# Three GEMM chunks moved into the first turn between windows, a last tile in two column halves, and maxima and a LayerNorm spread out

### Which function is being tuned?

```python
scores = inputs @ key_param_tokens.T                       # [.., 4096]
g = gelu(scores, approximate=False)
attn = (g / norm(g) * sqrt(4096)) @ value_param_tokens     # [.., 1024]
x = layernorm(x + attn)
h = act_quant(x) @ weight_quant(w1).T                      # [.., 4096]
h = silu(depthwise_conv1d(h, conv_w, conv_b))
y = act_quant(h) @ weight_quant(w2).T                      # [.., 1024]
x = layernorm(x + y)
# act_quant: scale = 127 / max|row|;  weight_quant: scale = 1 / mean|w|, values -1, 0, 1
```

### What was edited?

- The load of the convolution's weights (`cwb`) waits for the last load of `v`, and is issued behind the other first loads.
- The last attention tile before the feed-forward part (`i == nA - 1`, `tt == 1`) does only the first of its eight LayerNorm steps at once; the other seven come one per chunk in the first turn. The transposition of its result moves from chunk 4 to chunk 10, the preparation of window 1's scales from chunks 25 and 26 to chunk 20.
- `m3` is split in matmuls and the rest. In the first turn the matmuls of chunks 0, 1 and 2 of window 1 are issued right behind the load of that window, ahead of the joining of the maxima.
- In the first turn the two steps due (the evacuations of the last two attention tiles) come after `finals_b`, not before it.
- In every turn the second GEMM's first 32 steps are taken as 7, 7, 7, 7, 2, 2 with the chunks, not as 8, 8, 8, 8, 0, 0. The partial maxima of the first two groups of chunks go to every other chunk (13 to 19 and 21 to 27) instead of four in a row (12 to 15 and 20 to 23).
- The last 128 tokens are computed as two halves of 512 columns, one after the other; the first half's evacuation and statistics run under the second half's matmuls, the last scaling is shared by ScalarE and VectorE, and the output goes out in two transfers.

```diff
--- before.py
+++ after.py
@@ -270,11 +270,6 @@
             in_=v_in[:, D * vc_n * c:D * vc_n * (c + 1)]),
             (), f"qv{c}", 16))
 
-    O("sync", lambda s: s.dma_start(
-        out=cwb_sb[:].rearrange("p (c k) -> p c k", c=h32),
-        in_=cwb_in.rearrange("(c p) k -> p c k", p=128)), (), "qc", 16)
-    cwb_ok = sc.cur("qc")
-
     x_ld = {}
 
     def load_x(n):
@@ -400,6 +395,7 @@
         return d8 * kc_w * (128 * ss // kc_w) + kc_w * j + (128 * ss) % kc_w
 
     pend_yq = []
+    put_off = []
     later = []
 
     def ln1(n, tt, zb, ps, banks, mm_ok, rl2_ok):
@@ -538,6 +534,13 @@
             out=yqh[:].rearrange("p (j e) -> p j e", j=d8)[:, :, 2 * b - 2:2 * b],
             in_=yqT_sc.rearrange("(j p) t -> p j t", p=128)[:, :, TA * b - 1:TA * b + 1]),
             W(yqT_st[nT * b]), "qh", 16)
+
+    def load_cwb():
+        return O("sync", lambda s: s.dma_start(
+            out=cwb_sb[:].rearrange("p (c k) -> p c k", c=h32),
+            in_=cwb_in.rearrange("(c p) k -> p c k", p=128)), W(v_ok[-1]), "qc", 16)
+
+    cwb_ok = load_cwb()
 
     def load_ffn():
 
@@ -665,7 +668,9 @@
     win = [0]
     corr_w = corr[:].rearrange("p (w c e q) -> p w c e q", w=nW, e=2, q=2)
 
-    def m3(w, c):
+    mm3_ok = {}
+
+    def m3_mm(w, c):
         bk = c % (3 if w else 2)
         lo = 512 * bk
         for j in range(d8):
@@ -675,7 +680,14 @@
                 yqTw[:, j * TA:(j + 1) * TA], start=(j == 0), stop=(j == d8 - 1)),
                 W(yq_ok[w], got["w1"][c // 16], ms_free[bk]) if j == 0 else (),
                 "pe" if j == d8 - 1 else None)
-        ok = sc.cur("pe")
+        mm3_ok[(w, c)] = sc.cur("pe")
+
+    def m3(w, c):
+        if (w, c) not in mm3_ok:
+            m3_mm(w, c)
+        ok = mm3_ok[(w, c)]
+        bk = c % (3 if w else 2)
+        lo = 512 * bk
         if c == h32 - 1:
             fr["yqTw"] = ok
         hb = c % 3
@@ -872,6 +884,48 @@
                 load_y(n + 2)
 
         return [evac, stats, aggr, norm]
+
+    def last_tile(w):
+
+        tt, n = nT - 1, nT * nW - 1
+        pr, yb = tt % 2, n % 2
+        y_ok = yl.pop(n)
+        for h in range(ndh):
+            sl = slice(dw * h, dw * (h + 1))
+            for k in range(h32):
+                O("tensor", lambda t, k=k, h=h: t.matmul(
+                    pA[:, 1024 * pr + 512 * h:1024 * pr + 512 * (h + 1)],
+                    hq[:, TA * k + 128 * tt:TA * k + 128 * (tt + 1)],
+                    W2T[:, D * k + dw * h:D * k + dw * (h + 1)],
+                    start=(k == 0), stop=(k == h32 - 1)),
+                    W(hq_ok[(w, 1, k // NG)], got["w2"], pA_free[2 * pr]) if k % NG == 0
+                    else (), "pe" if k == h32 - 1 else None)
+            O("vector", lambda v, h=h, sl=sl: v.scalar_tensor_tensor(
+                yw[yb][:, sl], pA[:, 1024 * pr + 512 * h:1024 * pr + 512 * (h + 1)],
+                rh2[w % 2][:, tt:tt + 1], yw[yb][:, sl], ALU.mult, ALU.add),
+                W(sc.cur("pe"), rh2_ok[w], y_ok), "ve")
+            O("vector", lambda v, h=h, sl=sl: v.bn_stats(
+                bst[:, 6 * h:6 * (h + 1)], yw[yb][:, sl]), W(sc.cur("ve")), "ve")
+        O("vector", lambda v: v.bn_aggr(mvb[:], bst[:]), W(sc.cur("ve")), "ve")
+        mv_ok = sc.cur("ve")
+        O("vector", lambda v: v.tensor_scalar(veb[:], mvb[:, 1:2], 1e-5, None, ALU.add),
+          W(mv_ok), "ve")
+        rs_ok = O("gpsimd", lambda g: g.tensor_tensor(
+            rsb[:], veb[:], mhalf[:, 0:1], ALU.pow), W(sc.cur("ve"), fr["rsb"]), "gp")
+        O("vector", lambda v: v.tensor_scalar(
+            nmr[:], mvb[:, 0:1], rsb[:], -1.0, ALU.mult, ALU.mult),
+            W(rs_ok, mv_ok, fr["nmr"]), "ve")
+        nm_ok = sc.cur("ve")
+        O("scalar", lambda s: s.activation(
+            yw[yb][:, 0:dw], yw[yb][:, 0:dw], AF.Identity, scale=rsb[:], bias=nmr[:]),
+            W(nm_ok, rs_ok), "ac")
+        O("vector", lambda v: v.tensor_scalar(
+            yw[yb][:, dw:D], yw[yb][:, dw:D], rsb[:], nmr[:], ALU.mult, ALU.add),
+            W(nm_ok, rs_ok), "ve")
+        for h, ok in ((1, sc.cur("ve")), (0, sc.cur("ac"))):
+            O("sync", lambda s, h=h: s.dma_start(
+                out=out_hbm[128 * n:128 * (n + 1), dw * h:dw * (h + 1)],
+                in_=yw[yb][:, dw * h:dw * (h + 1)]), W(ok), f"qo{yb}", 16)
 
     def step_due(n=1):
         for _ in range(n):
@@ -976,6 +1030,10 @@
                 wstep(8 if means else 4, True)
                 later += steps
                 continue
+            if i == nA - 1 and tt == 1:
+                steps[0]()
+                put_off.extend(steps[1:])
+                continue
             for q, step in enumerate(steps):
                 step()
                 if i > 0 and q in (2, 7):
@@ -1026,12 +1084,14 @@
                 border_scales()
         if c in (4, 7, 10, 13):
             border_corr((c - 4) // 3)
-        if c == 4:
+        if put_off:
+            put_off.pop(0)()
+        if c == 10:
             emit_yq(*pend_yq.pop(0))
-        if c == 25:
+        if c == 20:
             got["ryw"] = (got["ryw"], sc.cur("ve"))
             got["d1"] = s_prep_a(1, pm0)
-        if c == 26:
+        if c == 20:
             got["s1"] = rows_to_all(pDf[:], last["pD"], got["d1"], pm0)
             last["pD"] = got["s1"]
 
@@ -1046,10 +1106,11 @@
                 quant(w, 1, g)
                 take(mm, 8)
                 step_due()
-            while mm:
+            while len(mm) > h32:
                 take(mm, 8)
                 step_due()
             step_due(len(due))
+            last_tile(w)
             break
         w1 = w + 1
         win[0] = w1
@@ -1058,10 +1119,7 @@
         if halves:
             quant(w, 1, halves.pop(0))
         for c in range(h32):
-            if c < 4:
-                take(mm, 8)
-            elif c >= 6:
-                take(mm, 1)
+            take(mm, 7 if c < 4 else 2 if c < 6 else 1)
             m3(w1, c)
             if first:
                 for k in range(0 if c == 0 else c + 2, min(c + 3, s32)):
@@ -1074,11 +1132,12 @@
             if first:
                 handover(c)
 
-            o, q = divmod(c - 12, 8)
-            if c >= 12 and q < 4:
+
+            o, q = ((c - 13) // 8, (c - 13) % 8 // 2) if c < 28 else (2, c - 28)
+            if c >= 28 or c >= 13 and c % 2 == 1:
                 part_max(8 * o, 8, 128 * q, 128 * q + 128,
                          (pm if o else runmax) if w1 else (pm0 if o else rm0))
-            if c == 24:
+            if c == 27:
                 join_max(w1)
             if c % 2 == 1 and halves:
                 quant(w, 1, halves.pop(0))
@@ -1099,6 +1158,8 @@
             load_window(w1 + 1)
         take(mm, 7)
         if first:
+            for c in range(3):
+                m3_mm(1, c)
             copy_s(1, got["s1"])
         else:
             step_due()
@@ -1107,9 +1168,11 @@
             part_max(c, 4, 0, TA, pm if w1 else pm0)
             join_max(w1)
         max_ok = sc.cur("ve")
-        step_due(2)
+        step_due(0 if first else 2)
         take(mm, 40)
         d_ok = finals_b(w1, max_ok)
+        if first:
+            step_due(2)
         take(mm, 9)
         finals_c(w1, d_ok)
         step_due(0 if first else 2)
```

### What did one profiled run look like?

One profiled execution on the slowest core, in us unless ns is written; L12 is line 12 of the kernel. 1 busy time (PEld: TensorE's weight loads), 2 busy tenths in 40 slices (PEclk: granted clock), 3 DMA queues, 4 the chain that ended last, 5 costly groups with the idle time before them and its releaser, 6 DMA issues.

```text
span 1935.9 us, 28258 instructions; the slowest of 8 cores (1928.6 to 1935.9 us)
## 1 busy us (share of the span) xinstructions
PE 1836.5 (95%) x8836; PEld 835.3 (43%) x8836; DVE 1380.8 (71%) x2040; ACT 1036.1 (54%) x1405; POOL 578.7 (30%) x602
## 2 busy tenths in 40 slices
PE   6999999999999999999986899999999999999998
PEld 2434444444444444444432344444444434444443
DVE  2228465655857676686687888888888888888892
ACT  4426354451605225051574667949588595876951
POOL 4001110101011010100350553817447173562820
PEclk9999999999999999999997999999999999999999
DMA  9983847464555546457300111111110101101012
GB/s 141 173 198 120 223 134 188 157 165 146 141 136 156 139 139 161 147 154 209 104 23 11 55 37 73 34 44 45 44 66 23 55 34 55 55 23 66 23 45 87
DMA packets 108101, 194.88 MB, mean 101 GB/s; under 512 B 20912, under 2 KB 49584, under 8 KB 106928
## 3 DMA queue, kind: packets, MB, share of 16 engines
q1 hardware_dynamic: 90416, 125.95, 22.1%
q0 software_dynamic: 17536, 67.12, 14.7%
HBM read 167.87 MB, written 50.33 MB: 113 GB/s over the span
## 4 chain that ended last, share of the span: by engine, by line
PE 59%; DVE 14%; ACT 8%; issue 8%; another core or an unknown queue 6%; DMA 3%; POOL 3%; DVEq 0%; POOLq 0%; ACTq 0%; SPq 0%
PE pA L495 18%; PE pB L893 15%; PE pA L821 15%; PE pB L672 8%; DVE X L720 3%; ACT X L698 3%; DVE X L682 2%; ACT R L749 2%; DVE Z L754 1%; POOL R L731 1%; DMA w2T_sc<-X 1%; ACT Z L710 1%; ACT R L705 1%; DVE X L913 1%
## 5 line engine op out<-in xcount | busy, mean ns | idle before, releaser
L672 PE MATMUL pB<-xT_sb,R 128*128 128x512 bf16 x2048 | 484.1, 381 | 30.5 <-DVE X L682 30.4
L821 PE MATMUL pA<-R 128*128 128x512 fp8e4 x2048 | 481.7, 381 | 4.7 <-ACT R L810 4.7
L893 PE MATMUL pB<-xT_sb,R 128*128 128x512 bf16 x2048 | 450.2, 380 | 22.2 <-DMA R<-kT 18.1
L495 PE MATMUL pA<-R 128*128 128x512 bf16 x1984 | 444.4, 380 | 2.8 <-DMA R<-v 1.9
L731 POOL TENSOR_TENSOR R<-X,R 128x512 f32<-128x512 f32 x240 | 316.0, 1319 | 279.5 <-DVE X L720 245.4
L672 PEld LDWEIGHTS pB<-xT_sb,R 128*128 128x128 fp8e4 x2048 | 197.3, 98 | 283.0 <-issue 56.3
L893 PEld LDWEIGHTS pB<-xT_sb,R 128*128 128x128 bf16 x2048 | 197.6, 98 | 266.1 <-issue 36.7
L821 PEld LDWEIGHTS pA<-R 128*128 128x128 bf16 x2048 | 200.9, 98 | 251.9 <-issue 17.0
L901 ACT ACTIVATE R<-pB 128x512 bf16<-128x512 f32 x256 | 151.7, 592 | 292.6 <-PE pB L893 292.0
L495 PEld LDWEIGHTS pA<-R 128*128 128x128 bf16 x1984 | 193.5, 98 | 235.5 <-issue 8.6
L698 ACT ACTIVATE X<-X,cwb_sb 128x512 f32<-128x512 f32 x256 | 205.7, 803 | 103.0 <-DVE X L682 97.1
(11 more groups left out here) (97 smaller groups left out, 1067.1 us busy)
## 6 DMA issues: line engine op xcount, KB each, us to landing
X<-w1T SPq DMA_DIRECT2D x128, 256.0 KB, 4.2
X<-w2T SPq DMA_DIRECT2D x128, 256.0 KB, 3.5
Z<-x POOLq DMA_DIRECT2D x32, 512.0 KB, 4.6
y_sc<-Z POOLq DMA_DIRECT2D x32, 512.0 KB, 4.0
Z<-y_sc SPq DMA_DIRECT2D x32, 512.0 KB, 3.2
out<-Z SPq DMA_DIRECT2D x32, 512.0 KB, 2.6
xT_sb<-xT POOLq DMA_DIRECT2D x8, 1024.0 KB, 12.0
R<-kT POOLq DMA_DIRECT2D x16, 512.0 KB, 37.0
```

The lines of the kernel that those rows point to most:

```text
L495: O("tensor", lambda t: t.matmul(dst, g_sb[:, k * TA + 128 * tt:k * TA + 128 * (tt + 1)], V_sb[:, k * D + dw * h:k * D + dw * (h + 1)], st ...
L672: O("tensor", lambda t, c=c, j=j, lo=lo: t.matmul(pB[:, lo:lo + TA], W1T[:, j * H + 128 * c:j * H + 128 * (c + 1)], yqTw[:, j * TA:(j + 1) ...
L821: O("tensor", lambda t, k=k, h=h, tt=tt, pr=pr: t.matmul(pA[:, 1024 * pr + 512 * h:1024 * pr + 512 * (h + 1)], hq[:, TA * k + 128 * tt:TA ...
L893: O("tensor", lambda t, ss=ss, j=j, lo=lo: t.matmul(pB[:, lo:lo + TA], KT[:, kcol(ss, j):kcol(ss, j) + 128], xT_sb[:, j * TA:(j + 1) * TA] ...
```

### How fast was the old version?

| what | value |
|---|---|
| median of 3 runs | 1938.88 us (1938.52 to 1939.99) |
| the profiled execution: time, span of its slowest core | 1937.58 us, 1935.9 us |
| spans of the cores | 1928.6 to 1935.9 us |
| PE busy | 1836.5 us (95%) |
| DVE (VectorE) busy | 1380.8 us (71%) |
| ACT (ScalarE) busy | 1036.1 us (54%) |
| POOL (GpSimd) busy | 578.7 us (30%) |
| mean granted TensorE clock | 0.987 to 0.988 of full speed on all cores |
| PE's share of the chain that ended last | 59%; DVE 14%, ACT 8%, "issue" 8% |
| first wait of L893 for the keys by DMA | 18.1 us |

### What was expected?

TensorE was taken to bound the kernel nearly everywhere, with the change acting where it idles behind VectorE. Terms 4 + 3 + 1 + 2 + 1.9 made about 12 us, so 1927 us, range 1919 to 1934.

### Faster or slower?

Run time went down by 1.6%.

The changed kernel took 1909.25 us (median of four; the three that count in the ratio took 1903.61, 1907.95 and 1910.55) beside 1938.7 us of the kernel before on the same chip: a ratio of 0.984, 95% interval 0.9814 to 0.9865, about 31 us faster. The profiled execution took 1903.61 us and is the fastest of its kernel, so its slowest core's span, 1901.9 us (1893.2 to 1901.9 us over the cores), stands 34.0 us under the span before, more than the medians differ.

The account below looks back on a forecast made before the run.

Parts of the forecast that it names:

- The step that failed: Turns after the first: about 24 us of waits for L682 remain in 32 pieces; spreading maxima and matmuls gains 2 us.
- the early chunks: First turn: three chunks, 24 matmuls, take 5.2 us out of the next turn; counted as 3 us, VectorE being nearly full.
- The fear that they would run late and hold up the transposes: First two turns: early chunks await their load, run at lowered clock, delay transposes some 3 us; with VectorE limiting, 1943 us.
- The two evacuations off the path to the scales: First turn: each evacuation is worth 1.29 us, but they then stand before the first quantization; counted as 1 us.
- The entry into the feed-forward part: TensorE's 4.9 us wait for L682 behind a whole LayerNorm; putting off seven steps gains 4 us, clock included.
- The tail: End of kernel: half of the evacuation, statistics and scaling leave it, a gain of 1.9 us.
- The moved load of the convolution's weights: Start of kernel: may let the first keys land sooner; no row prices it, counted at nothing.

### Why was the prediction wrong?

It forecast the right way and about 12 us, less than half of the 31 us that came.

A turn is one pass of the main loop, from the transposes of one window's maxima to those of the next; turn 1 is the first of them with both GEMMs.

**The main cause.** In turns 2 to 4 of the kernel before TensorE stood idle for 3.7 to 4.0 us each, because VectorE's work came in bursts: chunks with no second-GEMM steps between them, and maxima at four chunks in a row. A chunk can only start when VectorE has scaled the one three before it, which held the same one of three PSUM banks. Evening out both (7, 7, 7, 7, 2, 2 steps in place of 8, 8, 8, 8, 0, 0, and maxima at every other chunk), with nothing else of the change, took the kernel from 1944.16 to 1916.37 us, a ratio of 0.986 or 27 of the change's 31 us; each of turns 2 to 7 fell from 117.6 to 114.0 us. TensorE's waits for a scaled chunk in these six turns (between 1160 and 1850 us) went from 23.0 us in 30 pieces to 0.3 us in one. In the whole change, putting the maxima in a row again gave back 14 us, putting the steps back to 8, 8, 8, 8, 0, 0 gave back 13 us: neither is the whole, and they add up.

**The step that failed.** The forecast counted 24 us of such waits (its own rows give 30.4 - 4.9 = 25.5) and then booked 2 us of gain for them, as spreading "evens VectorE's load without lessening it". The premise is right and the conclusion is not: VectorE's busy time in a turn stayed at 100 us (100.34 and 99.96 us), but a turn lasted 117 us, so VectorE had 17 us of slack, while TensorE (113.5 us busy of 117.3) had hardly any idle time but these waits. Work moved by a chunk fitted into VectorE's slack, and nearly each microsecond of wait that went came off the turn: 21.7 us over the six turns where 2 us had been booked. The waits were to be booked nearly in full unless VectorE was shown full over the whole turn.

**What each spread is worth** could be read from the waits of one turn only roughly. The wait behind the chunks with no second-GEMM steps between them was 1.52 us, and putting the steps back made each of turns 2 to 7 longer by 2.3 us; the waits behind the maxima were 2.19 us, and putting the maxima back cost 1.45 us. Part of a wait that goes comes back at the transposes: those waited 5.6 us for VectorE in six turns with everything spread, and 1.5 us with the maxima in a row. With the steps put back, a new wait of 0.48 us came up late in the turn.

**Turn 1** fell by 10.2 us, from 129.8 to 119.5 us. With only the two spreads it took 123.6 us, 6.2 us less. Its waits for scaled chunks were only 2.5 us of that; a wait of a transposition for VectorE's quantization fell by 1.8 us (6.1 to 4.3), that of the transposes of the maxima by 0.6 us, and TensorE was busy 1.3 us less, at a granted clock of 0.92 in place of 0.91. Over all cores the spreads gave somewhat less, 129.1 to 124.3 us by the medians. Leaving the three early chunks (the matmuls of window 1 that run ahead of the transposes of window 0) out of the change made turn 1 longer by 4.3 us, and the kernel by about 3 us, which is within the intervals. The forecast had 3 us for the early chunks, near to that. The fear that they would run late and hold up the transposes was half right: they waited 5.7 us for their window and took 8.08 us for 24 matmuls at a granted clock of 0.65, against 5.34 us for as many at a clock of 1.00, but the transposes still waited 1.50 us for VectorE behind them, so nothing was held up.

```profile
1015.01 8.08 PE L677 MATMUL pB<-xT_sb,R 128*128 128x512 bf16 x24 [5.74 <-DMA xT_sb<-yqT_sc]
1024.60 0.63 PE L779 MATMUL pD<-identf,Z 128*128 128x128 f32 x4 [1.50 <-DVE Z L773]
```

**The two evacuations off the path to the scales** were to give 1 us. From the transposes to the first matmul of the second GEMM it took 11.26 us before and 10.18 us after: 1.1 us, as forecast. Whether that reached the end of the turn stays open: with the whole change but the early chunks, and so with the evacuations moved, turn 1 was 123.8 us, with only the spreads 123.6 us (by the medians over the cores 123.8 and 124.3).

**The entry into the feed-forward part** was to give 4 us. The wait of 4.9 us went, and the stretch from 910 to 930 us has 0.8 us of idle time and a clock of 0.96. From the transposition ahead of the first chunk to the end of the first window's chunks the kernel before took 98.2 to 99.5 us over the eight cores. In the changed kernel five cores took 93.8 to 94.3 us, 3.9 to 5.8 us less than the same core before, so there the 4 us came. The other three took 96.4 to 98.9 us; the slowest core, one of them, gained 3.0 us and two lost 0.7 us. There TensorE now comes to the matmuls of the border tokens (L636) before these have landed: on the slowest core 13 us behind the transposition, where the kernel before came to them 20 us behind it on its slowest core, so the old wait had hidden that load. The new wait is 0.79 us there; with it the granted clock fell (0.72 from 926 to 932 us), and the next chunk took 3.56 us, not 1.89:

```profile
926.54 1.76 PE L636 MATMUL pB<-yqh,R 128*128 128x14 bf16 x64 [0.79 <-DMA yqh<-yqT_sc]
...
928.38 3.56 PE L677 MATMUL pB<-xT_sb,R 128*128 128x512 bf16 x8
```

In the runs that put back one part of the change each and keep the put-off LayerNorm, this wait was up to 5.1 us on a core; in the kernel before and with the two spreads alone no core has it. Another 1.8 to 1.9 us went, on every core, to a wait for the scales of window 1, whose preparation now stands at chunk 20. How much of this term reached the total stays open: in the kernel before, the cores start this stretch up to 9 us apart.

**The tail** was to give 1.9 us and gave 1.8 us (from the last transposes to the end, 75.6 to 73.8 us). The evacuation and the statistics are now of 512 columns, and the scaling runs on two engines at once. Timeline of the changed kernel's end:

```profile
1894.84 0.75 DVE L903 SCALAR_TENSOR_TENSOR Z<-pA,rh,Z 128x512 f32<-128x512 f32 x1 [5.29 <-PE pA L896]
1895.70 0.69 DVE L907 BATCH_NORM_STATS2 bst<-Z 128x6 f32<-128x512 f32 x1
...
1898.21 0.55 DVE L922 TENSOR_SCALAR Z<-Z,rsb,nmr 128x512 f32<-128x512 f32 x1
1898.26 0.81 ACT L919 ACTIVATE Z<-Z,nmr,rsb 128x512 f32<-128x512 f32 x1 [11.38 <-DVE nmr L915]
```

**The moved load of the convolution's weights** was counted at nothing, and by the medians over the cores nothing of it reached the feed-forward part; the last section says what took it back.

The Trainium skill, "Perfetto Trace Analysis", section "Optimization Strategy", says that the same gap repeating on the engine that should be saturated can mean that there is not enough SBUF or PSUM for the next tile. This case's trace agrees that the repeated wait is one for a bank (30 waits, 23.0 us), and adds that the number of banks need not change: with the same three banks, and only VectorE's and TensorE's order moved, 0.3 us is left.

### What carries over to other kernels?

When an engine that is full on average waits again and again for one that is not, add up those waits over the loop and book them nearly in full for a change that merely spreads the second engine's work; its total need not fall (here 23.0 us of waits over six turns, 21.7 us of gain). Check first that the second engine has slack over one whole turn (here 100 us busy of 117), and that the work moved does not land on another wait. Then undo each spread by itself: the single waits in a trace tell where the loss is, but sized the two spreads here only to within about 0.8 us a turn. And ask what a wait has been hiding: here a load that landed under it became the next wait.

### What was not expected of the hardware?

The load of the convolution's weights is 64 KB in pieces of 16 bytes, some 4,100 packets. Issued first, as before, it landed after 40.2 us, and the first keys kept TensorE waiting 17.9 to 19.2 us over the eight cores; issued behind the last load of `v`, it landed after 13.9 us, and the keys' wait was 14.6 to 16.2 us. But it now runs beside the loads of `w1`, on which ScalarE computes means between its activations. ScalarE's timeline in the changed kernel, near 133 us:

```profile
133.25 0.63 ACT L304 ACTIVATE X<-X 128x512 f32<-128x512 f32 x1 [5.01 <-DMA X<-w1T]
...
136.37 0.63 ACT L304 ACTIVATE X<-X 128x512 f32<-128x512 f32 x1 [2.40 <-DMA X<-w1T]
```

TensorE then waits for ScalarE to free a bank:

```profile
139.06 8.75 PE L947 MATMUL pB<-xT_sb,R 128*128 128x512 bf16 x32 [4.26 <-ACT R L955]
```

Between 100 and 300 us that wait is 2.4 to 4.7 us on all eight cores of the changed kernel; with the load issued first it is at most 2.0 us on any core, in the kernel before as in the one with the two spreads alone. So the load's move gave back about what it won: the transposition ahead of the first feed-forward chunk starts at 907.7 us before and 908.6 us after, by the medians over the cores. That the small packets are the cause was read from these two places and not tried by a run of its own.
